# Attention input with a buffer of its own, transposed at the start of the turn

**Profiler page.** The page is one execution under the profiler, slowest core; times in us unless marked ns, Lnnn a source line. Parts: engine busy times, 40 slices in busy tenths (PEclk is TensorE's granted clock), DMA queues, the critical chain, the costliest instruction groups (busy, mean ns, idle before and its releaser), DMA issues. The chain is left out here.

```text
span 1664.6 us, 23116 instructions
## 1 busy us (share of the span) xinstructions
PE 1413.3 (85%) x8000; PEld 1106.3 (66%) x8000; DVE 815.1 (49%) x1974; ACT 637.6 (38%) x1108; POOL 263.7 (16%) x362
## 2 busy tenths in 40 slices
PE   5374888969879799697869838999999999999997
PEld 4253665746657566475556527888888889897986
DVE  6555675757747667576454304232324242424232
ACT  3040543536426346363433305333334242414140
POOL 4251424124141141322000000000000000000000
PEclk9676897979979799798987867999999999999999
DMA  2003232232311322313231114010101010101000
GB/s 78 13 26 105 70 94 75 66 102 86 106 65 63 108 79 75 106 54 127 77 98 64 46 53 182 1 39 1 38 0 38 0 38 0 38 0 39 1 13 13
DMA packets 47517, 94.67 MB, mean 57 GB/s; under 512 B 4304, under 2 KB 26064, under 8 KB 47056
## 3 DMA queue, kind: packets, MB, share of 16 engines
q1 hardware_dynamic: 42832, 80.61, 15.0%
q0 software_dynamic: 3456, 12.58, 2.3%
q10 hardware_dynamic: 1152, 0.52, 0.1%
HBM read 59.63 MB, written 33.55 MB: 56 GB/s over the span
## 5 line engine op out<-in xcount | busy, mean ns | idle before, releaser
L771 DVE TENSOR_REDUCE mxs<-bank 128x1 f32<-128x512 f32 (+2 forms) x384 | 183.3, 508 | 246.6 <-PE bank L964 234.0
L963 PE MATMUL bank<-kS,qS 96*128 96x512 f32 (+3 forms) x512 | 199.3, 433 | 113.0 <-DMA kS<-k_dram 95.7
L566 ACT ACTIVATE pt<-bank 128x512 f32<-128x512 f32 x320 | 190.4, 597 | 203.1 <-PE bank L980 200.4
L979 PE MATMUL bank<-qS,kS 98*128 98x512 f32 (+3 forms) x512 | 191.5, 419 | 13.6 <-DMA qS<-nmT 13.1
L963 PEld LDWEIGHTS bank<-kS,qS 96*128 96x128 f32 x512 | 116.2, 227 | 117.6 <-issue 50.9
L979 PEld LDWEIGHTS bank<-qS,kS 98*128 98x128 f32 x512 | 111.2, 217 | 24.3 <-DMA qS<-nmT 13.9
L1247 ACT ACTIVATE exact<-bank 128x512 f32<-128x512 f32 x80 | 47.9, 599 | 201.0 <-PE bank L1446 196.3
L964 PE MATMUL bank<-mask_q,ident 128*128 128x128 bf16 x512 | 123.0, 249 | 0.0
L1345 DVE TENSOR_TENSOR h_l<-exact,h_h 128x512 fp32r<-128x512 f32 x80 | 55.0, 692 | 135.2 <-ACT h_h L1248 135.0
L980 PE MATMUL bank<-mask_k,ident 128*128 128x128 bf16 x512 | 120.5, 245 | 0.0
L1360 DVE SCALAR_TENSOR_TENSOR xr_sb<-bank,wts,xr_sb 128x192 f32<-128x192 f32 x128 | 47.5, 413 | 129.2 <-PE bank L1460 129.2
(11 more groups left out here) (220 smaller groups left out, 3021.2 us busy)
## 6 DMA issues: line engine op xcount, KB each, us to landing
qS<-q_dram SPq DMA_DIRECT2D x64, 256.0 KB
kS<-k_dram SPq DMA_DIRECT2D x64, 256.0 KB
q_dram<-qkT SPq DMA_DIRECT2D x32, 256.0 KB
x_sb<-in_x POOLq DMA_DIRECT2D x8, 512.0 KB, 4.5
x_dram<-u POOLq DMA_DIRECT2D x8, 512.0 KB, 8.2
xr_dram<-xc POOLq DMA_DIRECT2D x8, 512.0 KB, 9.6
k_dram<-sq SPq DMA_DIRECT2D x16, 256.0 KB, 5.0
k_dram<-hz SPq DMA_DIRECT2D x16, 256.0 KB, 3.7
```

The source lines that it names most:

```text
L566: activation(pt[:, k % PTS, :], st_bank[k % 2][:], ACT.Exp).then_inc(exp_done, 1)
L771: last = nc.vector.tensor_reduce(m[:, h * 4 + i:h * 4 + i + 1], t[:, c:c + w], AX.X, ALU.max)
L963: mm(t[:, c:c + w], qS[0:SR, s, h, i * P:(i + 1) * P], kS[0:SR, s, h, 0:w], start=True, stop=False)
L979: mm(t[:, c:c + w], kS[0:SR + 2, s, h, j * P:(j + 1) * P], qS[0:SR + 2, s, h, j * P:T], start=True, stop=False)
```

**Timings so far.**

| what | value |
|---|---|
| time of the profiled execution | 1666.33 us |
| its span | 1664.6 us |
| TensorE busy | 1413.3 us, 85% |
| VectorE busy | 815.1 us, 49% |
| ScalarE busy | 637.6 us, 38% |
| GpSimd busy | 263.7 us, 16% |
| maxima on VectorE (L771) | 384 times, 508 ns each |
| convolution on VectorE (L693) | 96 times, 782 ns each |
| exp on ScalarE (L566) | 320 times, 597 ns each |

**Task.**

```python
# block 1, the mixer
xn = _layernorm(x, norm_w, norm_b)
xi, z = jnp.split(xn @ in_w.T + in_b, 2, axis=-1)       # 512 + 512 columns
xc = _silu(causal_conv4(xi, conv_w) + conv_b)
gate = sigmoid(mean((xc @ xproj_w.T)[..., 17:], -1))
y = (xc * gate + D * xc) * _silu(z)
return y @ out_w.T + out_b + x
# block 2, attention and experts
h = _rms(x, n1_w)
q, k, v = heads(wq), heads(wk), heads(wv)               # 16 heads of 16
q, k = _rms(q, qn_w), _rms(k, kn_w)
attn = softmax(causal(q @ k.T * 16 ** -0.5))
x = x + (attn @ v) @ wo.T                               # first 64 columns of the product zeroed
xf = _rms(x, n2_w)
# gate over 4 experts, top 2; moe = sum of 4 weighted experts, first 64 columns zeroed
return x + moe
```

**Modification.** The attention input gets buffers of its own (`hT_h`, `hT_l`) and is transposed in slot 0, the mixer input in slot 1. The q/k products (slots 2, 4, 6, 8) alternate with the input projection (slots 3 to 14), and the transposed q/k chunks come in slots 15 to 18. The buffer `qkT` is dropped: the two q chunks lie in `zT_h` and `zT_l`, so the next mixer input waits for their stores. The other steps of the mixer stand later in the turn; the q/k stores are issued at pair 3 instead of 4.

```diff
-            qkT = sb("qkT", [P, 2, 2, T], F32R)
+            hT_h, hT_l = sb("hT_h", [P, KC, T], F32R), sb("hT_l", [P, KC, T], F32R)
...
+            qk_parts = [(zT_h[:, 0, :], zT_l[:, 0, :]), (zT_h[:, 1, :], zT_l[:, 1, :]),
+                        (sq_parts[:, 0, :], sq_parts[:, 1, :]), (hz_parts[:, 0, :], hz_parts[:, 1, :])]
...
-            FRONT = {"zt": [0, 0], "in": [2, 3, 4, 5, 6, 7, 8, 9], "ht": [12, 12], "gate": [15],
-                     "qk": [14, 14, 14, 16], "v": [26, 27, 28, 29], "qt": [22, 22, 24, 24], "out": [18, 20]}
+            FRONT = {"zt": [1, 1], "in": [3, 5, 7, 9, 11, 12, 13, 14], "ht": [0, 0], "gate": [19],
+                     "qk": [2, 4, 6, 8], "v": [26, 27, 28, 29], "qt": [15, 16, 17, 18], "out": [22, 24]}
...
-            SILU, Y, STATS_OUT, X1, HZ, STATS, NORM = 13, 16, 23, 25, 32, 33, 38
-            GUESS, NEWTON, SCALE = 17, (18, 18), 19
+            SILU, Y, STATS_OUT, X1, HZ, STATS, NORM = 17, 20, 27, 29, 35, 36, 39
+            GUESS, NEWTON, SCALE = 10, (11, 11), 12
...
-                            if p == 4 and qkv is not None and att is not None:
+                            if p == 3 and qkv is not None and att is not None:
                                 store_qk(t, qkv)
...
-                        if c < 2 and not is_first(b):
-                            act.wait_ge(qk_out[c], b * 32)
...
                                 for c in due(FRONT, "zt", slot):
+                                    if not (isinstance(mix, int) and mix < 2):
+                                        act.wait_ge(qk_out[c], (mix - 1) * 32)
                                     move_hi(t, f"zt{c}", zT_h[:, c, :], at["norm_w"][:, c:c + 1], z_hi)
...
-                        fb.now_full(split(bank[:, 0:n], lambda c: (zT_h[:, c, tok], zT_l[:, c, tok]),
+                        fb.now_full(split(bank[:, 0:n], lambda c: (hT_h[:, c, tok], hT_l[:, c, tok]),
                                           lambda c: (wqkv_h[:, c, cols], wqkv_l[:, c, cols])), use)
```

More of the change, by code:

```diff
@@ L207, in mixer_attention_experts @@
             ms, rqk, nt = (sb(n, [P, NT * 2 * H]) for n in ("ms", "rqk", "nt"))
-            qkT = sb("qkT", [P, 2, 2, T], F32R)
+            hT_h, hT_l = sb("hT_h", [P, KC, T], F32R), sb("hT_l", [P, KC, T], F32R)
             v2 = sb("v2", [P, NT, D])
-            qk_parts = [qkT[:, 0, :, :], qkT[:, 1, :, :], sq[:].bitcast(F32R),
-                        hz[:].rearrange("p i d -> p (i d)").rearrange("p (l t) -> p l t", l=2).bitcast(F32R)]
+            sq_parts = sq[:].bitcast(F32R)
+            hz_parts = hz[:].rearrange("p i d -> p (i d)").rearrange("p (l t) -> p l t", l=2).bitcast(F32R)
+            qk_parts = [(zT_h[:, 0, :], zT_l[:, 0, :]), (zT_h[:, 1, :], zT_l[:, 1, :]),
+                        (sq_parts[:, 0, :], sq_parts[:, 1, :]), (hz_parts[:, 0, :], hz_parts[:, 1, :])]
             v = sb("v", [P, NT, H, 32])
@@ L342, in store_qk @@
                                     dst = k_dram[one(b), :, :, part, c - 2, :].rearrange("b r d t -> (b r) d t")
-                                sp.dma_start(dst, qk_parts[c][:, part, :].bitcast(F32)).then_inc(qk_out[c], 16)
+                                sp.dma_start(dst, qk_parts[c][part].bitcast(F32)).then_inc(qk_out[c], 16)
                     def stack(b, pair):
@@ L373, in turn @@
                         for p in range(NPAIR):
-                            if p == 4 and qkv is not None and att is None:
+                            if p == 3 and qkv is not None and att is None:
                                 store_qk(t, qkv)
-                            if p == 4 and qkv is not None and att is not None:
+                            if p == 3 and qkv is not None and att is not None:
                                 store_qk(t, qkv)
@@ L540, in qk_transposed @@
                     def qk_transposed(t, b, c):
-                        if c < 2 and not is_first(b):
-                            act.wait_ge(qk_out[c], b * 32)
-                        move_hi(t, f"qt{c}", qk_parts[c][:, 0, :], at["qn_w"] if c < 2 else at["kn_w"], qk_hi)
+                        move_hi(t, f"qt{c}", qk_parts[c][0], at["qn_w"] if c < 2 else at["kn_w"], qk_hi)
                     def values(t, b, i):
@@ L600, in turn @@
                                 for c in due(FRONT, "ht", slot):
-                                    move_hi(t, f"ht{c}", zT_h[:, c, :], at["n1_w"][:, c:c + 1], h_hi)
+                                    move_hi(t, f"ht{c}", hT_h[:, c, :], at["n1_w"][:, c:c + 1], h_hi)
                             if mix is not None and slot == SILU:
@@ L845, in turn @@
                                 for c in due(FRONT, "ht", slot):
-                                    move_lo(t, f"ht{c}", zT_l[:, c, :], zT_h[:, c, :], at["n1_w"][:, c:c + 1],
+                                    move_lo(t, f"ht{c}", hT_l[:, c, :], hT_h[:, c, :], at["n1_w"][:, c:c + 1],
                                             h_hi, qkv * KC + c + 1)
@@ L858, in turn @@
                                     w = at["qn_w"] if c < 2 else at["kn_w"]
-                                    move_lo(t, f"qt{c}", qk_parts[c][:, 1, :], qk_parts[c][:, 0, :], w, qk_hi, qkv * 4 + c + 1)
+                                    move_lo(t, f"qt{c}", qk_parts[c][1], qk_parts[c][0], w, qk_hi, qkv * 4 + c + 1)
                             if mix is not None:
```

**Effect.** The kernel now needs 2.7% less time.

| | before | after |
|---|---|---|
| median of the runs | 1668.44 us | 1622.57 us |
| ratio (95% interval) | | 0.9734 (0.968 to 0.9789) |
| profiled execution, its span | 1666.33, 1664.6 us | 1624.05, 1622.4 us |
| TensorE busy | 1413.3 us | 1412.0 us |

The kernel became faster by 46 us. Forecast were 95 us, and 1622.57 us lies above the range of 1542 to 1612 us.

A forecast was written before the change was run, and what follows sets the result against it. TensorE was taken to pace the mixer and attention part, except for its waits for the next batch's keys. From 1667 us, 125 gained and 30 given back made about 1572 us, 8 in 10 between 1542 and 1612 us.

The forecast's parts named there:

- the forecast's other terms: All but the returning clock: the keys' wait, about 11 us in some seven turns, 10 in the first, less 30 given back.
- The wait goes: Late in the turn, TensorE's wait for the next batch's keys goes in nearly every turn, about 11 us each.
- The clock comes back, 6 us a turn: After the keys' wait, TensorE's granted clock recovers: about 4 us in the next stretch plus 2 us for what follows.
- The forecast's 13 us a turn: Net gain of a steady turn: 11 us of wait and 6 of clock, less 4 given back.
- Some of the gain is given back, 4 us a turn: In the convolution's slots TensorE waits for busy VectorE, which gets squares, Newton steps and scaling: 4 us a turn, 30 us.
- Seven turns at the same price: Mixer and attention part: about 11 + 6 us gained in each of some seven turns, 115 us; about 10 in the first.
- The way to a slower kernel: VectorE paces slots 2 to 14, late norms delay next transposes, some 17 us a turn: 1675 us; slower by over 1% 0.04.

**Why the forecast had the right direction and twice the size.**

The main cause of the measured gain is that TensorE no longer waits for the next batch's keys, which go through memory: 95.7 us of such waits before the change and 2.7 us after it, 11.5 us in each steady turn. With the changed kernel's q/k chunks and their stores put back late, and all else left as changed, 41.4 us of that wait returned, and 34 to 38 of the 46 us were lost again (1660.3 against 1622.6 us). With the wait at this place taken out of the old order instead, by loading the stacks from the batch before and ahead of this batch's stores, the kernel took 1646.3 us, 26 us less than the kernel before.

The step that failed is the clock that the forecast counted as coming back, 6 us in each of seven turns. TensorE's busy time fell by 1.3 us in the whole execution, where these 42 us were forecast. Its idle time fell by 40.9 us; the forecast's other terms come to 53 us.

Point by point:

- **The wait goes: right.** The forecast was that the load of the keys would have some 15 us until its product. In the turn that was looked at there were 13.5 us, and the product did not wait.
- **The clock comes back, 6 us a turn: wrong, and most of what was missing.** Before the change the products behind the long wait ran at a clock of 0.64 for 16 us, which cost about 6 us, and the forecast took that as a price of this one wait. The price was read rightly, but it did not go with the wait: TensorE's busy time for the same products was 91.2 us in a steady turn before and 91.7 after (1413.3 and 1412.0 us in all). The forecast's 13 us a turn became 6.0, and 6.5 of the missing 7.0 us are this term. After the change the clock was low behind shorter waits: 0.74 in the stretch with the waits for the gate and the output product, 0.50 for the last microseconds of the turn. With three kinds of small waits taken away together, it still stood at 0.50 for 9 us after a wait of 1.55 us. The Trainium skill, page "TensorE: Matmul & The Clock Gate", section "A second HAM failure mode: psum-queue depth-cycling", describes such a swing between the two levels in a kernel with small idle times between its groups of products; the stretches here agree with it, at 0.50, which is 1.2 GHz, and 1.00, which is 2.4 GHz. That the small waits are what lowers the clock here was not shown by a run that changed them alone.
- **Some of the gain is given back, 4 us a turn: about right in size, by luck, and wrong in place.** TensorE's idle time in a steady turn fell by 6.5 us and not by 11.5, so 5.0 us came back. The forecast put them on VectorE's load in the slots of the convolution. In these slots TensorE waited for no maxima in the four steady turns. Of the turn's time 3.7 us came in its last ten slots, where the waits for the transfer of the row maxima rose from 0.1 to 2.9 us a turn, and 1.8 us in the slots before, where the waits for the gate and the output product now take 1.6 us each (of these 5.5 us, 0.5 are busy time). Over the run the waits for the maxima rose from 14.7 to 27.4 us, for the transfer of the row maxima from 13.1 to 37.8 us, for the gate from 3.0 to 12.8 and for the output product from 2.5 to 12.8 us.
- **Seven turns at the same price: wrong.** The first turns gained 15.3 us, where 10 were forecast, and the five that follow 22.5 us in all, the first of these five nothing (99.3 us before, 100.9 after). The last stretch, from turn 7 to the experts' first load, took 292.1 us before and 289.3 us after, though two of the seven waits lie in it: its 18.9 us of waits for keys gave place to waits for the rows (11.3 to 23.5 us) and for the maxima (7.0 to 12.2 us). Only the first of its turns has mixer work that could cover these.
- **The way to a slower kernel did not come.** In the third steady turn after the change VectorE was 71.9 of 99.3 us busy, and the norms at the end of the turn held up nothing long.

What stays of the new waits is not a sum of prices. With the row transfer left out the kernel took 1612.5 us, with copies for the SiLUs 1606.3 us, with the value products moved to the end of the turn 1610.1 us, and with the row transfer, the SiLUs and the order of the stores changed together 1609.7 us. TensorE's idle time in a steady turn was 8.2 to 9.1 us in the changed kernel and in all these variants: a wait that was removed was replaced by the next one (without the row transfer, 13 us more for the maxima and 17 us more for loads; with the three changes together, 49 us more for loads).

The last ten slots of a turn took 23.7 us after the change, and still 23.7 us with some 3 us more products in them, so TensorE's work is not what sets their length. Without the row transfer they took 20.5 us, as long as before the change (20.0 us). So the transfer holds up these slots, as far as one profiled execution of each can tell; how much of the 3.2 us is its wait and how much the clock was not isolated. Nor was it shown apart what the 1.8 us in slots 0 to 29 consist of; with copies for the SiLUs these slots took 74.9 us, as long as before the change.

**What to carry to other kernels.**

A long wait is worth what comes after it is removed, not its length: 11.5 us a turn were worth 6.0 here. A part of the difference is waits for the rows of maxima, which rose (from 13.1 to 43.4 us over the run) also when the wait was taken out of the old order; another part, the gate and the output product, comes from the new order itself, in which these waits rose from 5.5 to 25.6 us in all. Before adding up waits, ask how long each other transfer in the same stretch takes from issue to use (7.8 us for the row maxima in the turn looked at), since it may be the next wait. Count a returning clock only where the stretch will have no other waits; the busy time of the same products before and after tells whether it came.

**What the runs showed that had not been expected.**

- A transfer of 8 KB of row maxima, left out, changed the time by nothing that the runs can tell before the change (ratio 0.999, 0.9966 to 1.0014) and by about 10 us after it, at the edge of the noise. In the turn looked at it was issued at 540.07 and the product that needs it started at 547.87, 7.8 us later, with loads of the stacks under way; TensorE waited for it in the last 1.9 us of these.
- TensorE's busy time on the same 8000 products differed by up to 32 us between the variants: 1399.7 us with copies for the SiLUs, 1412.0 us in the changed kernel, 1431.6 us with the late chunks. With three kinds of small waits gone it was 1414.9 us, no lower; but that was the slowest of four executions (1616.6 us, the others 1605.2 to 1611.5), and the one with the copies the fastest of four, so whether the clock took a removed wait back is not shown.
- An earlier store of q and k, ahead of another store in the same issuing engine's order, raised VectorE's wait for that other store from 13.1 to 53.3 us. With the order put back this wait was gone, and a steady turn took 99.6 us against 100.5, so TensorE hardly felt it there.
